# Mixture-of-experts block on one core: routing of the first batch ahead of the second batch's scan, rows freed by a copy of their token numbers, and the second batch's up sweep on VectorE

## The chip, the core and the metric

The kernel runs on one core of a Trainium2 chip. Its engines are TensorE (PE in the profile), VectorE (DVE), ScalarE (ACT), GpSimd (POOL) and SyncE (SP), which here only starts transfers. Each engine runs its own list of instructions in order and waits on semaphores. SP's transfers go over the hardware queue q1, GpSimd's indirect ones (scatters by a list of row numbers) over the software queue q0; both share the core's 16 DMA engines. The metric is the device time of one execution in microseconds (us).

## The reference

The input x has 2 batches of 512 tokens with 256 channels, all in float32. Two layers follow, each with a layer norm ahead and a layer norm behind, added to its input:

```python
# attention part, per batch
ct = concat([shifted, x], -1)                     # token before and token, 512 wide
xv = sigmoid(relu(ct @ W_act.T));  re, im = pairs of channels of xv
m = cummax(sqrt(re*re + im*im), axis=1)           # along the tokens
re, im = re / m, im / m
kv = associative_scan(complex product, (re, im), axis=1)
out = (kv @ W_val.T) * sigmoid(relu(ct @ W_rec.T)) ** 4
# expert part, over all 1024 tokens
w, idx = top_k(softmax(x @ gate_w.T), 6);  w = w / sum(w)      # 64 experts
y[t] = sum over the 6 of w * (silu(x[t] @ w1[e].T) @ w2[e].T)  # w1: 176 x 256
out = y + (silu(g) * u) @ shared_down.T           # shared: g, u of 352
```

## The kernel before

All engines' programs are written out by hand in `moe_block`; the order of an engine's work is the order of its block, and semaphores tie the blocks together. Tokens lie on 128 partitions in 8 chunks (NT), four (TB) for each batch.

**Attention.** Z holds real and imaginary parts with channels on partitions and a batch's 512 tokens along the free dimension. The running complex product is a tree: `level` with distances UP = (1, 2, 4, 8) is the up sweep, `scan_blocks` multiplies across blocks of 16, and `level` with UP reversed is the down sweep. A level over n pairs is four elementwise operations (L943 to L946 on VectorE, L437 to L440 on GpSimd): two of 2n elements and two of n. Ahead of it Z is scaled by the inverse running maximum (L1097 to L1101; on GpSimd `scale`, L427 to L431). For batch 0 VectorE does the first 13/16 of the tokens (CUT) and GpSimd the rest; batch 1's scaling and up sweep are on GpSimd alone, beside batch 0's down sweep and residual on VectorE, and its down sweep is shared. `kv_done` then releases the product with W_val on TensorE (`product_v`, L658), and `residual` on VectorE (L974 and on) multiplies by the gate, normalises, adds to x and normalises again. TensorE transposes the result (`turn`), VectorE and ScalarE copy the columns (`columns`, L991), and `logits` follows.

**Routing.** `choose` (from L1002) finds the top six of each token, TensorE's `rank` counts each token's place among its expert's rows, and `place` (to L1024) writes the slot numbers. Each expert has 1024 row slots in the DRAM tensor x_slots. GpSimd's `send` (L472) scatters 128 rows of 264 floats with one indirect transfer: 6 choices times 8 chunks are 48. A row carries its token's number beside its 256 values. Choice k = 5 is a token's lowest-numbered expert, so expert 0 needs only the sends of k = 5, expert 1 those of k = 4 too, and from expert 5 on all 48 are needed. `copy_rows` on ScalarE (L558) makes the six copies of the rows.

**Experts.** 64 experts and two extra blocks (for experts with over 128 rows) are worked off as 66 steps. SP loads the 128 rows of an expert (`load_rows`, L308) into one of eight buffers xg, and weights of two experts at a time (`load_pair`, L304; 128 x 1504 floats) into one of eight buffers. TensorE transposes the rows (L817), VectorE copies them (`take_rows`, L1145), TensorE forms the hidden layer (L799, L802), ScalarE applies silu (L607, L608), TensorE forms the output (L809, L810), VectorE copies it to one of eight buffers yS (`take_output`, L1152), and GpSimd scatters it to the DRAM tensor y_rows (L494), with the token numbers read from the row buffer xg. So the next rows go into a buffer only when the scatter of eight steps earlier has landed:

```python
sp.wait_ge(scat[s % 8], scattered(s))
load_rows(s + 8)
```

**Tail.** y_rows holds six results per token. Those of choices 5, 4 and 3 are loaded and added by VectorE with their weights (L1201), those of 2, 1 and 0 by TensorE with diagonal matrices of the weights (L870). VectorE adds the two (L1207), and the last layer norm and residual go pair by pair of chunks (L894 to L1194).

## Time and profile before

| | us |
|---|---|
| median of three runs | 331.31 (330.5 to 331.47) |
| the profiled execution | 331.7 |
| its span, first to last instruction | 330.0 |
| busy: TensorE | 247.4 (75%) |
| busy: VectorE | 173.2 (52%) |
| busy: GpSimd | 153.9 (47%) |
| busy: ScalarE | 109.1 (33%) |

The span is shorter than the execution's own time, since it leaves out start and end. The shares of busy time are means over stages with different limits: attention, then routing with the sends, then the experts, then the tail. What holds a stage is read from the chain of work that ended last and from the engines' timelines in that stage.

### The profile page before, as it was taken

To read this page: it belongs to the slowest core of one execution; us is meant where nothing else is said; L and a number is where in the kernel's file an instruction comes from. 1 tells how busy PE (TensorE), PEld (TensorE's weight loads), DVE (VectorE), ACT (ScalarE), POOL (GpSimd) and SP (SyncE) were. 2 spreads that over 40 slices of the span, in tenths; PEclk is the share of its full clock that TensorE was granted. 3 is DMA by queue.
4 is the path that set the end of the run, shared out by engine and by line. 5 is a ranking of instruction groups with operands and counts; after the bars stand their busy time and mean duration, and the time that the engine had idled before them with its cause. 6 is when DMAs were issued, how large, how long until landed. Compare 5 with 4: busy or idle time off the path is not lost.

```text
span 330.0 us, 4309 instructions
## 1 busy us (share of the span) xinstructions
PE 247.4 (75%) x1312; PEld 196.9 (60%) x1312; DVE 173.2 (52%) x500; ACT 109.1 (33%) x254; POOL 153.9 (47%) x205
## 2 busy tenths in 40 slices
PE   5749914937958996466987997999998957980680
PEld 5324803724617654455976996898786947970570
DVE  4359995779783860113655673343333321337495
ACT  3482580139527315111221221234333321230032
POOL 6018299206377777775483443444444331551000
PEclk9987985878795999579999999999999997996597
DMA  6999999940022323446778988889989864268922
GB/s 224 365 341 342 348 386 388 424 204 0 19 98 98 114 99 128 137 139 194 260 276 264 337 291 303 303 298 316 299 271 299 282 170 128 82 210 280 331 74 95
DMA packets 45511, 76.05 MB, mean 230 GB/s; under 512 B 4720, under 2 KB 37040, under 8 KB 45488
## 3 DMA queue, kind: packets, MB, share of 16 engines
q1 hardware_dynamic: 39920, 60.35, 55.8%
q0 software_dynamic: 5568, 15.42, 12.5%
q8 instruction: 12, 0.20, 0.2%
q14 instruction: 11, 0.09, 0.1%
HBM read 44.08 MB, written 31.67 MB: 230 GB/s over the span
## 4 chain that ended last, share of the span: by engine, by line
PE 33%; DMA 24%; DVE 16%; issue 12%; POOL 10%; ACT 2%; SPq 2%; POOLq 0%; ACTq 0%; DVEq 0%
DMA y_rows<-zbuf,early 11%; DMA early<-x_slots 9%; POOL x_slots L472 8%; PE bank L641 5%; PE bank L799 4%; PE bank L810 4%; PE bank L809 4%; PE bank L802 4%; DVE stats L894 3%; PE bank L658 3%; PE bank L649 3%; PE bank L817 2%; PE bank L870 2%; DMA rows<-y_rows 1%; POOL y_rows L494 1%
## 5 line engine op out<-in xcount | busy, mean ns | idle before, releaser
L494 POOL DMA_INDIRECT y_rows<-zbuf,early x64 | 61.4, 960 | 78.2 <-DVE zbuf L1152 76.0
L1152 DVE COPY zbuf<-bank 128x256 f32<-128x256 f32 x66 | 28.1, 425 | 77.3 <-PE bank L810 67.8
L607 ACT ACTIVATE hT<-bank 128x128 f32<-128x128 f32 x66 | 18.3, 277 | 120.7 <-PE bank L802 120.7
L472 POOL DMA_INDIRECT x_slots<-rows,slot_i x48 | 47.7, 995 | 19.5 <-issue 13.7
L799 PE MATMUL bank<-xT,w_sb 128*128 128x128 f32 x264 | 41.8, 283 | 4.2 <-issue 4.2
L1145 DVE COPY xT<-bank 128x256 f32<-128x256 f32 x66 | 27.6, 418 | 32.2 <-PE bank L817 32.1
L817 PE MATMUL bank<-ident,early 128*128 128x128 f32 x128 | 26.3, 287 | 21.7 <-DMA early<-x_slots 21.5
L802 PE MATMUL bank<-xT,w_sb 128*112 128x128 f32 x264 | 41.2, 280 | 0.0
L809 PE MATMUL bank<-w_sb,hT 128*128 128x256 f32 x132 | 40.9, 392 | 0.0
L810 PE MATMUL bank<-w_sb,hT_r 112*128 112x256 f32 x132 | 40.4, 388 | 0.0
L799 PEld LDWEIGHTS bank<-xT,w_sb 128*128 128x128 f32 x264 | 36.1, 198 | 4.4 <-issue 4.4
L817 PEld LDWEIGHTS bank<-ident,early 128*128 128x128 f32 x128 | 16.8, 144 | 33.9 <-DMA early<-x_slots 28.9
L802 PEld LDWEIGHTS bank<-xT,w_sb 128*112 128x112 f32 x264 | 35.0, 184 | 0.0
L810 PEld LDWEIGHTS bank<-w_sb,hT_r 112*128 112x128 f32 x132 | 26.0, 197 | 3.8
L689 PE MATMUL bank<-x2nT,sgu_sb 128*128 128x512 f32 (+1 forms) x48 | 24.6, 664 | 0.7 <-issue 0.7
L658 PE MATMUL bank<-wval_sb,zbuf 128*128 128x256 f32 x32 | 11.8, 540 | 14.2 <-issue 11.9
L870 PE MATMUL bank<-rows,hidT 128*128 128x256 f32 x48 | 12.8, 434 | 11.9 <-DMA rows<-y_rows 11.9
L641 PE MATMUL bank<-early,wact_sb 128*128 128x512 f32 x32 | 16.9, 689 | 6.3 <-ACT early L572 4.5
L809 PEld LDWEIGHTS bank<-w_sb,hT 128*128 128x128 f32 x132 | 20.6, 197 | 0.2 <-ACT hT_r L608 0.2
L870 PEld LDWEIGHTS bank<-rows,hidT 128*128 128x128 f32 x48 | 10.6, 223 | 14.1 <-issue 12.3
L503 ACT ACTIVATE rs<-ve 128x4 f32<-128x4 f32 (+1 forms) x10 | 2.0, 204 | 51.1 <-DVE ve L903 51.1
L658 PEld LDWEIGHTS bank<-wval_sb,zbuf 128*128 128x128 f32 x32 | 8.7, 282 | 16.4 <-issue 12.3
(173 smaller groups left out, 374.6 us busy)
## 6 DMA issues: line engine op xcount, KB each, us to landing
w_sb<-pairs SPq DMA_DIRECT2D x32, 752.0 KB, 6.5
x_slots<-hidT SPq DMA_DIRECT2D x8, 1056.0 KB, 12.7
early<-x_slots SPq DMA_DIRECT2D x64, 132.0 KB, 3.9
y_rows<-zeros SPq DMA_DIRECT2D x6, 1024.0 KB, 10.9
rows<-y_rows SPq DMA_DIRECT2D x3, 1024.0 KB, 6.1
rows<-y_rows SPq DMA_DIRECT2D x8, 384.0 KB, 6.5
x_sb<-x SPq DMA_DIRECT2D x4, 256.0 KB, 3.8
y_rows<-zbuf,early POOLq DMA_INDIRECT x64, 4.7
```

What stands on the lines that cost most here:

```text
L472: pool.indirect_dma_start(x_slots, bass.IndirectOffsetOnAxis(ap=slot_i[:, c, k:k + 1], axis=0), xrow[b][:, j, k, :], None).then_inc(sent[k ...
L494: pool.indirect_dma_start(y_rows, bass.IndirectOffsetOnAxis(ap=src.bitcast(U32), axis=0), yS[:, s % 8, :], None).then_inc(scat[s % 8], 16)
L641: mm = pe.matmul(bank[4 + 2 * b + m][:], wact_sb[:, k, m, :], xnT[:, k % KC, b, late:late + T], start=(k == 0), stop=(k == 2 * KC - 1))
L658: mm = pe.matmul(bank[4 + c // 2][:, C * (c % 2):C * (c % 2) + C], Z[:, m, b, P * (c % TB):P * (c % TB) + P], wval_sb[:, m, :], start=(m = ...
L799: pe.matmul(h_b[u][:, 0:P], w[:, PK * k + P * u:PK * k + P * u + P], xT[:, u, k, :], start=(k == 0), stop=(k == KC - 1))
L802: mm = pe.matmul(h_b[u][0:HALF + IR, P:2 * P], w[:, PK * k + 2 * P:PK * k + PK], xT[:, u, k, :], start=(k == 0), stop=(k == KC - 1))
L809: pe.matmul(y_b[u][:, 0:C], hT[:, u, :], w[:, PW2 + C * u:PW2 + C * u + C], start=True, stop=False)
L810: pe.matmul(y_b[u][:, 0:C], hT_r[0:HALF + IR, u, :], w[0:HALF + IR, PW2 + 2 * C:PW], start=False, stop=True).then_inc(y_ps, 1)
L817: mm = pe.transpose(x_b[s % 2][:, P * k:P * k + P], src[:, P * k:P * k + P], ident[:])
L870: mm = pe.matmul(sum_b[p][:, C * (c % 2):C * (c % 2) + C], diag[:, c, k, :], yb[c][:, k, :], start=(k == 0), stop=(k == LOW - 1))
L1145: dve.tensor_copy(xT[:, s % 2].rearrange("p k t -> p (k t)"), x_b[s % 2][:, 0:C]).then_inc(xT_done, 1)
L1152: dve.tensor_copy(yS[:, s % 8, :], y_b[s % 2][:, 0:C]).then_inc(y_done, 1)
```

## The change

- Batch 1's scaling and up sweep go from GpSimd to VectorE, behind batch 0's residual; its whole down sweep goes to VectorE too. Batch 1's running maximum follows batch 0's down sweep, and its inverse on ScalarE follows the gates.
- Batch 0's logits come ahead of the shared expert's first product, its ranks between that product's halves; `choose(0)` and `place(0)` stand between the levels of batch 1's up sweep. `send(0)` no longer waits for batch 1's scan; its 24 transfers count on a semaphore of their own, and `send` waits once, ahead of its loop.
- VectorE copies an expert's token numbers out of the row buffer (`token_i`), and SP reloads the buffer when that copy is done, not when the scatter has landed.
- Eight more places for weight pairs lie in the buffers rows0 and rows1 once these have been sent; pairs 8 to 11 are loaded after `send(0)`. The extra blocks' weights go into the buffer of the attention weights, and are loaded at step 12 instead of 50.
- y_rows is ordered by partition, then chunk, so that eight rows of a partition lie side by side. Choices 5 to 2 are loaded one by one, 1 and 0 in four transfers. For chunks 2 to 7 TensorE adds VectorE's part into PSUM, and statistics and norm read PSUM. TensorE runs ten and then five products with no use for the result between the last expert and the sums.

```diff
+        attw = sb("attw", [P, 8 * KC * P])
+        wact_sb = attw[:, 0:4 * KC * P].rearrange("p (k m c) -> p k m c", k=2 * KC, m=2)
+        wrec_sb = attw[:, 4 * KC * P:8 * KC * P].rearrange("p (k c) -> p k c", k=2 * KC)
+        wx = attw[:, 0:PW]
...
+        w_at = [w_sb[:, j, :] for j in range(RING)] + [r[:, PW * j:PW * j + PW] for r in (rows0, rows1) for j in range(4)]
+        token_i = sb("token_i", [P, 16], I32)
...
+        def home(q):
+
+            return q if q < 2 * RING else q % RING
+
+        def loaded(q):
+
+            return 16 * (1 + (q >= 2 * RING) + (q >= 3 * RING))
+
...
-            yr = y_rows[0:YTRASH].rearrange("(k c p) d -> p k c d", k=TOPK, c=NT)
+            yr = y_rows[0:YTRASH].rearrange("(k p c) d -> p k c d", k=TOPK, c=NT)
...
             def load_pair(q):
 
-                sp.dma_start(w_sb[:, q % RING, :], pairs[q]).then_inc(w_ld[q % RING], 16)
+                sp.dma_start(w_at[home(q)], pairs[q]).then_inc(w_ld[home(q)], 16)
...
+            sp.wait_ge(sent_first, 16 * TOPK * TB)
+            for q in range(RING, RING + 4):
+                load_pair(q)
+
             for s in range(8):
                 if s < TOPK:
-                    sp.wait_ge(sent[TOPK - 1 - s], 16 * NT)
+                    sp.wait_ge(sent[TOPK - 1 - s], 16 * TB)
                 load_rows(s)
...
             for s in range(E - 8):
-                if s == E - 2 * RING + 2:
+                if s == 12:
                     load_extra()
-                if s % 2 and s // 2 + RING < E // 2:
+                sp.wait_ge(token_done, s + 1)
+                load_rows(s + 8)
+                if s % 2 and s < RING:
+                    load_pair(s // 2 + RING + 4)
+                if s % 2 and RING <= s < 3 * RING:
+                    sp.wait_ge(y_ps, s + 1 - RING)
+                    load_pair(s // 2 + RING + 4)
+                if s % 2 and 4 * RING <= s < 6 * RING:
                     sp.wait_ge(y_ps, s + 1)
                     load_pair(s // 2 + RING)
-                sp.wait_ge(scat[s % 8], scattered(s))
-                load_rows(s + 8)
-
-            for s in range(NB - TOPK - 7, NB - TOPK):
+
+            for s in range(NB - TOPK - 8, NB - TOPK):
                 sp.wait_ge(scat[s % 8], scattered(s))
             for k in range(TOPK)[::-1]:
                 s = NB - 1 - k
                 sp.wait_ge(scat[s % 8], scattered(s))
-                if k >= LOW:
+                if k >= 2:
...
-            scale(1, 0)
-            for dist in UP:
-                level(1, 2 * dist - 1, dist)
...
-
-            pool.wait_ge(blocks_done, 1)
-            for dist in UP[::-1]:
-                level(1, CUT + dist - 1, dist)
...
-            pool.wait_ge(share_done, 3)
-            pool.wait_ge(kv_done, 2)
-            positions(1)
...
             def send(b):
 
+                pool.wait_ge(slot_done, b + 1)
+                pool.wait_ge(copies_done, TB * b + TB)
                 for k in range(TOPK)[::-1]:
                     for j in range(TB):
                         c = TB * b + j
-                        pool.wait_ge(copies_done, c + 1)
-                        pool.wait_ge(slot_done, b + 1)
                         pool.indirect_dma_start(x_slots, bass.IndirectOffsetOnAxis(
-                            ap=slot_i[:, c, k:k + 1], axis=0), xrow[b][:, j, k, :], None).then_inc(sent[k], 16)
+                            ap=slot_i[:, c, k:k + 1], axis=0), xrow[b][:, j, k, :], None).then_inc(sent[k] if b else sent_first, 16)
...
             send(0)
+            pool.wait_ge(kv_done, 2)
+            positions(1)
             pool.wait_ge(pos_done, 4)
...
-                if s == 8:
+                if s == 4:
...
                 pool.wait_ge(y_done, s + 1)
-                src = xz[:, s - X0, C:C + 1] if is_extra(s) else xg[:, expert(s) % 8, C:C + 1]
-                pool.indirect_dma_start(y_rows, bass.IndirectOffsetOnAxis(ap=src.bitcast(U32), axis=0),
+                pool.wait_ge(token_done, s + 1)
...
-            first_inv(1)
             gate_r(0)
             gate_r(1)
+            first_inv(1)
...
+                    copy_rows(0)
                     gate_r(2)
                     gate_r(3)
                     gate_silu(0)
-                    copy_rows(0)
...
+            KEEP = 10
...
-            gate_up(0)
             pe.wait_ge(w_in["gate"], 16)
             pe.wait_ge(y_mul, 2)
             logits(0)
+            gate_up(0, (0,))
+            pe.wait_ge(consts, 15)
+            rank(0)
+            gate_up(0, (1,))
             pe.wait_ge(kv_done, 2)
-            pe.wait_ge(share_done, 3)
             pe.wait_ge(z_th, 4)
             product_v(2)
-            pe.wait_ge(consts, 15)
-            rank(0)
             product_v(3)
...
+                return wx if is_extra(s) else w_at[home(expert(s) // 2)]
...
+            def add_rows(k, c, rows):
+
+                return pe.matmul(in_sum(c), diag[:, c, k, :], rows, start=(k == 2 and c % 2 == 0),
+                                 stop=(k == 0 and c == 1))
+
+            pe.wait_ge(h_done, 2 * NB)
+            for _ in range(KEEP):
+                pe.matmul(h_b[0][:], ident[:], x2nT[:, 0, 0:T], start=True, stop=True)
             pe.wait_ge(ext_done, 1)
...
+            pe.wait_ge(ya_in[LOW], 16)
+            for _ in range(KEEP // 2):
+                pe.matmul(h_b[0][:], ident[:], x2nT[:, 0, 0:T], start=True, stop=True)
+            pe.wait_ge(ya_in[2], 16)
+            for c in range(NT):
+                add_rows(2, c, ya[2][:, c, :])
             for p in range(4):
-                pe.wait_ge(yb_in[p], 32)
+                pe.wait_ge(yb_in[p], 16)
                 for c in (2 * p, 2 * p + 1):
-                    for k in range(LOW):
-                        mm = pe.matmul(sum_b[p][:, C * (c % 2):C * (c % 2) + C], diag[:, c, k, :], yb[c][:, k, :],
-                                       start=(k == 0), stop=(k == LOW - 1))
+                    for k in (1, 0):
+                        mm = add_rows(k, c, yb[:, k, c, :])
+                if p:
+                    pe.wait_ge(high_done, 1)
+                    pe.matmul(in_sum(2 * p), ident[:], work[:, 2 * p, :], start=False, stop=False)
+                    mm = pe.matmul(in_sum(2 * p + 1), ident[:], work[:, 2 * p + 1, :], start=False, stop=True)
                 mm.then_inc(sum_ps, 1)
...
             scan_blocks(0)
-            dve.wait_ge(z_sq, 4)
-            dve.tensor_scalar(Z[:, :, 1, :], Z[:, :, 1, :], 1.0, None, ALU.add).then_inc(z_plus, 1)
-            running_max(1)
             for dist in UP[::-1]:
                 level(0, 3 * dist - 1, T, dist)
             dve.tensor_copy(nt0[:, 0:1], nt0[:, 0:1]).then_inc(kv_done, 1)
+            dve.wait_ge(z_sq, 4)
+            running_max(1)
             residual(0)
+            dve.wait_ge(inv_act, 2)
+            dve.wait_ge(pk, 2)
+            m, v = mag2[:, 1, :], inv[:, 1, :]
+            link(dve.scalar_tensor_tensor(m, v, -0.5, v, ALU.mult, ALU.mult))
+            link(dve.tensor_tensor(m, m, peak[:, 1, :], ALU.mult))
             columns(0)
-            dve.wait_ge(share_done, 2)
+            link(dve.scalar_tensor_tensor(v, m, 1.5, v, ALU.add, ALU.mult))
+            for m in range(2):
+                mark(dve.scalar_tensor_tensor(Z[:, m, 1, :], Z[:, m, 1, :], 1.0, v, ALU.add, ALU.mult))
+            settle()
+            level(1, 2 * UP[0] - 1, T, UP[0])
+            choose(0)
+            level(1, 2 * UP[1] - 1, T, UP[1])
+            place(0)
+            for dist in UP[2:]:
+                level(1, 2 * dist - 1, T, dist)
             scan_blocks(1)
-            dve.tensor_copy(nt0[:, 0:1], nt0[:, 0:1]).then_inc(blocks_done, 1)
-            for dist in UP[::-1]:
-                level(1, 3 * dist - 1, CUT, dist)
+            level(1, 3 * UP[-1] - 1, T, UP[-1])
+            for dist in UP[-2::-1]:
+                level(1, 3 * dist - 1, T, dist)
             dve.tensor_copy(nt0[:, 0:1], nt0[:, 0:1]).then_inc(kv_done, 1)
-            choose(0)
-            place(0)
             dve.wait_ge(init_done, 16 * (E // 8 + TOPK + 1))
             gate_up(0)
...
+                src = xz[:, s - X0, C:C + 1] if is_extra(s) else xg[:, expert(s) % 8, C:C + 1]
+                dve.tensor_copy(token_i[:, s % 16:s % 16 + 1], src.bitcast(I32)).then_inc(token_done, 1)
...
                 settle()
+            dve.tensor_copy(nt0[:, 0:1], nt0[:, 0:1]).then_inc(high_done, 1)
             for p in range(4):
-                cs = slice(2 * p, 2 * p + 2)
                 dve.wait_ge(sum_ps, p + 1)
-                link(dve.tensor_tensor(work[:, cs, :], sum_b[p][:].rearrange("p (c d) -> p c d", c=2), work[:, cs, :],
-                                       ALU.add))
-                stats_of(work, (2 * p, 2 * p + 1))
+                if p == 0:
+                    link(dve.tensor_tensor(work[:, 0:2, :], sum_b[0][:].rearrange("p (c d) -> p c d", c=2),
+                                           work[:, 0:2, :], ALU.add))
+                stats_of(in_sum if p else in_work, (2 * p, 2 * p + 1))
```

## Rows read from the trace of the kernel before

**Rows 1.** The page's chain of work that ended last, shares by line

```profile
DMA y_rows<-zbuf,early 11%; DMA early<-x_slots 9%; POOL x_slots L472 8%; PE bank L641 5%; PE bank L799 4%; PE bank L810 4%; PE bank L809 4%; PE bank L802 4%; DVE stats L894 3%; PE bank L658 3%; PE bank L649 3%; PE bank L817 2%; PE bank L870 2%; DMA rows<-y_rows 1%; POOL y_rows L494 1%
```

**Rows 2.** Timeline, GpSimd: start, length, line, form, idle before and releaser

```profile
88.19 1.19 POOL L472 DMA_INDIRECT x_slots<-rows,slot_i  x1 [5.22 <-DVE slot_i L1024]
...
93.49 1.36 POOL L472 DMA_INDIRECT x_slots<-rows,slot_i  x1 [0.30 <-issue]
...
120.00 0.96 POOL L472 DMA_INDIRECT x_slots<-rows,slot_i  x1 [0.30 <-issue]
...
149.28 0.97 POOL L472 DMA_INDIRECT x_slots<-rows,slot_i  x1 [0.30 <-issue]
```

**Rows 3.** Timeline, VectorE, scans to slots

```profile
37.98 0.18 DVE L946 TENSOR_TENSOR zbuf<-rows 128x16 f32<-128x16 f32 x1
...
46.20 2.42 DVE L945 TENSOR_TENSOR zbuf<-rows 128x127 f32<-128x127 f32 x1
...
53.84 0.15 DVE L1112 COPY nt<-nt 128x1 f32<-128x1 f32 x1
...
60.66 0.69 DVE L974 TENSOR_TENSOR work<-bank,r 128x512 f32<-128x512 f32 x1 [1.02 <-PE bank L658]
...
71.42 0.69 DVE L991 COPY x2nT<-bank 128x512 f32<-128x512 f32 x1 [1.80 <-PE bank L634]
72.03 0.26 DVE L943 TENSOR_TENSOR rows<-zbuf 128x62 f32<-128x62 f32 x1
...
75.89 0.15 DVE L1117 COPY nt<-nt 128x1 f32<-128x1 f32 x1
...
81.84 0.15 DVE L1120 COPY nt<-nt 128x1 f32<-128x1 f32 x1
...
87.05 0.18 DVE L1024 TENSOR_SCALAR slot_i<-topk 128x24 uint32<-128x24 f32 x1
...
89.41 0.66 DVE L974 TENSOR_TENSOR work<-bank,r 128x512 f32<-128x512 f32 x1
...
93.32 0.69 DVE L983 TENSOR_TENSOR x_sb<-x_sb,work 128x512 f32<-128x512 f32 x1
...
105.71 0.42 DVE L1002 COPY below<-bank 128x256 f32<-128x256 f32 x1 [1.20 <-PE bank L667]
...
110.44 0.18 DVE L1024 TENSOR_SCALAR slot_i<-topk 128x24 uint32<-128x24 f32 x1
```

**Rows 4.** Timeline, TensorE: W_val products, transposes of experts' rows, last output

```profile
54.09 6.54 PE L658 MATMUL bank<-wval_sb,zbuf 128*128 128x256 f32 x16 [11.94 <-issue]
...
153.95 0.44 PE L817 MATMUL bank<-ident,early 128*128 128x128 f32 x2 [3.07 <-DMA early<-x_slots]
...
289.35 0.38 PE L817 MATMUL bank<-ident,early 128*128 128x128 f32 x2
...
291.32 0.38 PE L817 MATMUL bank<-ident,early 128*128 128x128 f32 x2
...
295.53 0.60 PE L810 MATMUL bank<-w_sb,hT_r 112*128 112x256 f32 x2
```

**Rows 5.** Windows: stretch, PE, PEld, DVE, ACT, POOL busy; PEclk, DMA share, GB/s

```profile
54.09:57.60 3.51, 3.51 (x8) 2.83 (x9) 0.00 (x0) 0.00 (x0) 3.35 (x6) 0.50 1.07 392
82.57:85.20 2.63, 2.63 (x10) 1.99 (x11) 1.59 (x13) 2.63 (x3) 0.40 (x2) 0.72 0.00 0
88.16:95.19 7.03, 7.03 (x17) 2.63 (x15) 6.38 (x23) 1.30 (x3) 5.48 (x6) 1.00 0.21 77
...
176.00:212.00 36.00, 32.20 (x224) 28.77 (x225) 19.29 (x43) 7.84 (x32) 15.27 (x16) 1.00 0.90 306
```

**Rows 6.** Timeline, SP's queue: transfers for the extra blocks, first and last of ten

```profile
265.12 1.47 SPq L323 DMA_DIRECT2D r<-x_slots  x2
...
271.83 0.34 SPq L334 DMA_DIRECT2D w_sb<-w2b  x1
```

**Rows 7.** Timeline, VectorE, the last sum of the tail

```profile
322.30 0.69 DVE L1207 TENSOR_TENSOR work<-bank,work 128x512 f32<-128x512 f32 x1
```

More of the change, by code:

```diff
@@ L88, in moe_block @@
         LOW = TOPK // 2
-        ya = {k: rows0[:, NT * C * n:NT * C * (n + 1)].rearrange("p (c d) -> p c d", c=NT)
-              for n, k in enumerate(range(LOW, TOPK))}
-        yb = [rows1[:, LOW * C * c:LOW * C * (c + 1)].rearrange("p (k d) -> p k d", k=LOW) for c in range(NT)]
+        ya = [r[:, NT * C * n:NT * C * (n + 1)].rearrange("p (c d) -> p c d", c=NT)
+              for r in (rows1, rows0) for n in range(LOW)]
+        yb = rows1[:, 0:2 * NT * C].rearrange("p (k c d) -> p k c d", k=2, c=NT)
         def scan_part(n, k):
@@ L213, in moe_block @@
         xg_in = [sem(f"xg_in{j}") for j in range(8)]
-        w_ld = [sem(f"w_ld{j}") for j in range(RING)]
+        w_ld = [sem(f"w_ld{j}") for j in range(2 * RING)]
         w_ext = [sem(f"w_ext{n}") for n in range(EXTRA)]
@@ L224, in moe_block @@
         scat = [sem(f"scat{j}") for j in range(8)]
-        ya_in = {k: sem(f"ya_in{k}") for k in ya}
+        ya_in = {k: sem(f"ya_in{k}") for k in range(2, TOPK)}
         yb_in = [sem(f"yb_in{p}") for p in range(4)]
@@ L228, in moe_block @@
         diag_done = sem("diag_done")
+        high_done = sem("high_done")
         sum_ps = sem("sum_ps")
@@ L350, in _ @@
                 sp.wait_ge(scat[s % 8], scattered(s))
-                if k >= LOW:
+                if k >= 2:
                     sp.dma_start(ya[k], yr[:, k]).then_inc(ya_in[k], 16)
-            for c in range(NT):
-                sp.dma_start(yb[c], yr[:, 0:LOW, c, :]).then_inc(yb_in[c // 2], 16)
+            for p in range(4):
+                sp.dma_start(yb[:, :, 2 * p:2 * p + 2, :], yr[:, 0:2, 2 * p:2 * p + 2, :]).then_inc(yb_in[p], 16)
             with sp.If(sp.value_load(ext_i[0:1, 2 * EXTRA:2 * EXTRA + 1], min_val=0, max_val=1)):
@@ L622, in _ @@
                 first_rsqrt(6 + p, 2 * p, 2)
-                normalise(6 + p, in_work, work, 2 * p, first=0, n=2)
+                normalise(6 + p, in_work, in_sum if p else in_work, 2 * p, first=0, n=2)
         @block.tensor
```

60 lines of the change are left out of this document (28 added, 32 removed).

## The prediction

> **What bounds the kernel now.** I read the chain of work that ended last first, because no engine is busy for more than three quarters of the span. Its shares by line [rows 1] name three things in the middle of the run: scatters of expert results, loads of expert rows, and GpSimd's 48 sends of rows to their slots. Then I read GpSimd's timeline [rows 2]: the sends run without a break from 88.19 to 149.28, one every 1.27 (the last 24 from 120.00 on). So between 88 and 150 nothing but the sends sets the time, although the second batch's slots, which the last 24 need, were ready at 110.62 (the last row of [rows 3]). Third, VectorE's timeline [rows 3] for what comes ahead of the first send: batch 0's down sweep from 38.16 to 53.84, its residual, batch 1's sweeps, choice and placing. A subtraction of 127 elements took 2.42 there, beside GpSimd's sweep of batch 1; without it a multiplication of 62 took 0.26. Last, TensorE [rows 4]: with all rows at hand it takes an expert every 1.97 (289.35 to 291.32). From the rows of expert 5 (153.95), the first that need every send, 60 such steps and the 4.8 from the last transpose (291.32) to the end of the last output (296.13) would end at 277.0. They ended at 296.13, so 19.1 of the expert loop is waiting. The tail from there to the end of the span is 33.9.
>
> The changed terms follow one path; I add them on the profile's own time axis.
>
> **Batch 0's scan.** The two VectorE steps for batch 1 leave, and GpSimd has nothing to do beside it. Batch 1's block scan shows VectorE nearly alone: five levels of 62, 60, 56, 48 and 32 elements from 72.03 to 75.89 [rows 3]. An operation of 512 elements took 0.69 (60.66) and one of 62 took 0.26 (72.03), so an element costs about 1 ns. A level of e elements has two operations of e and two of e/2, together 3e; for the five that is 0.77 of the 3.86, and the rest makes 0.62 a level. So a level costs about 0.62 + 0.003 e, and the down sweep of 62, 126, 254 and 510 elements 5.3. Above, bound it by batch 1's down sweep beside GpSimd's share (75.96 to 81.84 for 13/16 of the width), which scales to about 6.6. I take 5.5: the end moves from 53.84 to 43.7. The running maximum of batch 1, put behind it, runs under the matmuls that follow.
>
> **First product and residual.** The 16 matmul records took 6.54 after an idle stretch of 11.94 [rows 4]; the granted clock was 0.50 in the first half, the lower of the two levels, 1.2 GHz. The eight that came after a short idle, at 82.57, took 2.63 at a mean of 0.72, some of each level [rows 5]. All at 2.4 GHz the 16 would take about 3.5, half of the 7.03 that 16 of twice the columns took at 88.16, granted clock 1.00 [rows 5]. Here the engine is busy until 42.15, where its idle of 11.94 began, and idles under 2, so I take twice the middle row, 5.2 (bounds 3.5 and 6.54). The second residual multiplication starts at 43.9 + 5.2 = 49.1 instead of 60.66.
>
> **Slots of batch 0.** From that multiplication to the column copy is 10.8 (60.66 to 71.42, the last 1.8 a wait that takes the first two scaling steps). Logits now follow the columns directly, as they did for batch 1, where the choice began 16.3 after the multiplication (89.41 to 105.71): 65.4. VectorE meanwhile has the copy (0.7), three scaling steps of 512 elements (0.7 each) and the first level (0.62 + 0.003 x 512 = 2.2), ending at 64.9; they cost nothing by 0.5, and all above that would be late one for one. Choice and placing took 5.3 for batch 0, from 81.92 to 87.23, with 1.7 of waiting for the ranks; the second level (1.4) goes into that wait. Slots: 70.7; first send, 1.0 later as before [rows 2, 3], 71.7 instead of 88.19. The copies of the rows, moved ahead of the gates on ScalarE, are ready before.
>
> **The sweep that moves.** Behind the slots come levels of 128 and 64 elements (1.0 and 0.8), the block scan (3.9) and the down sweep (5.5): 81.9. Before, the end was 81.84 [rows 3]. So the move itself wins nothing: VectorE does in a row what GpSimd did beside it, and only the earlier start pays for that. Two things change around it. TensorE has idled some ten us by then, so its products go at the lower clock, as those of 54.09 did, 6.54 in all; the ranks, which sat between the two halves before, are gone. The second multiplication starts at about 88.8 instead of 89.41; I count 0.4 earlier. And the sweep now runs beside the sends.
>
> What that does, the rows show a little of: VectorE's addition of two SBUF tensors at 93.32 took its usual 0.69, while the send that began at 93.49 took 1.36 instead of 0.97 [rows 2, 3]. With 0.4 on each of some ten sends, the first 24 end at 71.7 + 31 + 4 = 107. That is 4 before batch 1's slots, so it is free; its cover is that gap. If it were gone each us would count.
>
> The Trainium skill speaks against this placement ("SBUF — State Buffer", Who interferes with whom): a VectorE instruction with two SBUF inputs and a GpSimd instruction that reads SBUF take one port pair in turn, and whoever comes second waits for the whole instruction. By that rule batch 0's scan gains as above, and the trace agrees (the 2.42 for 127 elements); for the new neighbours it gives the second and third rivals below. By the row of 93.49 the sum stays as it is; by the rule it is theirs.
>
> **Sends.** Batch 1's slots come at 110.62 − 0.4 = 110.2. GpSimd waits there, and so batch 1's chain, not GpSimd, is late next. Send 25 starts at 111.2 instead of 120.00: 8.8 earlier. The waits hoisted out of the loop could save at most the 0.30 ahead of each send, 7 in all; its releaser is “issue”, no wait that the profile shows [rows 2], so I take nothing.
>
> **Expert loop.** Expert 5 starts at 153.95 − 8.8 = 145.2. The row loads now wait for the token copy, which follows the transposes at once, not for a scatter's landing; a scatter is needed only eight experts (15.8) later. So I let all 19.1 of waiting go: end at 145.2 + 118.2 + 4.8 = 268.2. The 66 token copies of 0.15 (the one-element copies in [rows 3]) hide in VectorE's wait for each output; uncovered they are 9.9. Weights: twelve pairs are in before the loop and four follow in its first steps; the rest come in two runs of eight, one pair per two experts. SP's new wait for the first 24 sends stands ahead of row loads that need later sends anyway. In such a run 770 KB of weights (128 x 1504 floats), 270 of rows (2 x 128 x 264) and 262 of scatters (2 x 128 x 256) go in 3.94, 330 GB/s. The trace shows 306 GB/s at a share of 0.90 [rows 5], which at 1.00 is 340, so it fits, narrowly. The extra blocks' transfers held SP's queue from 265.12 to 272.17 [rows 6]; they now come at expert 12, ahead of the load of row 20, which TensorE needs 15.8 after expert 12. That leaves 8.7 for a landing, which took less than the 4.7 from the last send to expert 5's transposes [rows 2, 4].
>
> **Tail.** After the last output TensorE runs ten dummy products of 512 columns, 0.88 each (16 records, eight products, in 7.03 [rows 5]), waits for the rows of k = 3, five more, eight products of 256 (0.44), four for the first sum: 8.8 + 4.4 + 3.5 + 1.8, and about 0.5 between, is 19.0. Three further sums at six products each (2.6) put the last at 26.9. VectorE needs 7.7 from there (322.30 [rows 7] to 330.0), less the dropped addition 0.7: 33.9, as now. The better packing of the loads is covered by the dummies. The dummies follow TensorE's busiest stretch, so I count them at 2.4 GHz, as the eight of 88.16; each that ran at 1.2 GHz would cost 0.9 more. I take 0 for the tail, from −2 (the three additions dropped, 2.1, with no dummy in the way) to +3 (three or four of them at the lower clock).
>
> **Sum.** 268.2 + 33.9 = 302.1 of span. The profiled run took 331.7 for a span of 330.0, and the median of the runs is 0.4 below it: 302.1 + 1.7 − 0.4 = 303.4, forecast **303.5**.
>
> **Rivals.**
> *Rows late in the loop (0.17).* If transfers stay at 306 GB/s, two experts take 4.25 instead of 3.94 in both runs: 16 times 0.3 is 5; with SP's 7 uncovered as well 12. Time 308 to 315. For it: the share of 0.90; against: the loop needs such a rate only in two runs, far ahead of use.
> *The sends and the sweep hinder each other a little (0.10).* If the sends are held until the sweep ends at 81.9, 24 sends end at 113.5: 2.3 late. If VectorE loses half of each send's 0.97 over nine sends, 4.4. Time 305.5 to 310.
> *They hinder each other wholly: slower (0.02).* If every send held VectorE's two-input work for its whole 0.97 of 1.27, 11.2 of sweep would take 47: 36 late, time 339. It decides from 28 us of delay on. Against: the addition at 93.32 was not lengthened at all.
> *The loop keeps its waiting (0.03).* Were the token copy not what frees the rows (the result buffers waiting for scatters instead), the 19.1 stay: 322.6. Against: those are eight deep as well and waited for after the product.
> *Clock and tail kinder (0.08).* Products at full rate in both places (1.7 and 3.1), a shorter tail (2), or shorter gaps between the sends: 296 to 300.
>
> **Numbers.** The likeliest case has 0.60, with 300 to 307. The range 298 to 313 leaves out the kind end, the upper end of the first rival and the two heavy ones, about 0.15. A measurement can tell about 0.3%, 1 us here (the three runs spread over 1.0): faster 0.97, same 0.01, slower 0.02.
>
> **What would show it.** In the changed profile: the first product near 44 and its 16 records near 5.2; first send near 72; batch 1's end of scan near 82; a gap of some 4 to 8 on GpSimd ahead of send 25, near 111; transposes without waits on row loads after about 145, every 1.97; the last output near 268, and a tail of 34. It would be wrong if GpSimd showed no gap (the sends still bind), if loads of rows stood in the chain of work after expert 6, if VectorE's levels beside sends were far above 0.62 + 0.003 e, or if the dummy products ran at a granted clock of 0.50.

## The result, and the profile after

The changed kernel takes **305.21 us** (median of 10 runs, 303.87 to 307.81), the kernel before 331.45 beside it (326.52 to 333.17): a ratio of **0.928**, 95% interval 0.923 to 0.934. The forecast was 303.5, with 298 to 313 as range. Ratios leave out executions more than 1.5% above the fastest of their kernel, and the profiled one before (331.7) is among these, so that the two profiled executions lie further apart (27.0) than the ratio has it (some 24).

The profiled execution of the changed kernel took 304.7 with a span of 302.6, against 330.0 before: 27.4 less. Three stretches make it up. Expert 5's transposes start at 143.81 instead of 153.95 [rows 4]: 10.1. From there to the end of the last output it is 124.85 instead of 142.18: 17.3. The tail behind the last output is 33.9 as before.

VectorE in the changed kernel (start, us, line, what). It answers to [rows 3]: batch 0's scan ends at 43.88 instead of 53.84, the second residual multiplication is at 49.55 instead of 60.66, the slots follow at 70.81, batch 1's sweep ends at 82.73, its slots come at 108.83.

```profile
43.88 0.15 DVE L1144 COPY nt<-nt 128x1 f32<-128x1 f32 x1
...
49.55 0.69 DVE L1009 TENSOR_TENSOR work<-bank,r 128x512 f32<-128x512 f32 x1 [0.97 <-PE bank L676]
...
51.79 0.16 DVE L944 SCALAR_TENSOR_TENSOR nt<-rs 128x4 f32<-128x4 f32 x1 [0.27 <-ACT rs L521]
...
70.81 0.18 DVE L1059 TENSOR_SCALAR slot_i<-topk 128x24 uint32<-128x24 f32 x1
...
72.06 0.27 DVE L978 TENSOR_TENSOR rows<-zbuf 128x64 f32<-128x64 f32 x1
...
82.73 0.15 DVE L1168 COPY nt<-nt 128x1 f32<-128x1 f32 x1
...
88.31 0.69 DVE L1009 TENSOR_TENSOR work<-bank,r 128x512 f32<-128x512 f32 x1
...
108.83 0.18 DVE L1059 TENSOR_SCALAR slot_i<-topk 128x24 uint32<-128x24 f32 x1
```

GpSimd in the changed kernel, which answers to [rows 2]. The first send goes at 72.01 instead of 88.19; the 24th ends at 102.74; then GpSimd waits 6.57 for batch 1's slots, where it had no gap before. What sets send 25 now is batch 1's chain on VectorE and TensorE, no longer the sends.

```profile
72.01 1.18 POOL L488 DMA_INDIRECT x_slots<-rows,slot_i  x1 [35.74 <-issue]
...
82.44 1.09 POOL L488 DMA_INDIRECT x_slots<-rows,slot_i  x1 [0.30 <-issue]
...
94.03 1.12 POOL L488 DMA_INDIRECT x_slots<-rows,slot_i  x1 [0.31 <-issue]
...
101.78 0.96 POOL L488 DMA_INDIRECT x_slots<-rows,slot_i  x1 [0.31 <-issue]
...
109.78 1.00 POOL L488 DMA_INDIRECT x_slots<-rows,slot_i  x1 [6.57 <-DVE slot_i L1059]
...
139.11 0.97 POOL L488 DMA_INDIRECT x_slots<-rows,slot_i  x1 [0.30 <-issue]
```

TensorE in the changed kernel, for [rows 4]: the two products (L676), expert 5's transposes (143.81) and the two after it, the last output (L828), the dummy products (L872, L894) and the sums (L867). The step of expert 5 takes 3.55, the next 2.13, then 1.97 each without a wait for rows.

```profile
44.14 5.38 PE L676 MATMUL bank<-wval_sb,zbuf 128*128 128x256 f32 x16 [2.63 <-issue]
...
82.94 5.33 PE L676 MATMUL bank<-wval_sb,zbuf 128*128 128x256 f32 x16 [11.68 <-DVE nt L1168]
...
97.96 1.07 PE L652 MATMUL bank<-ident,rows 128*128 128x128 f32 x8 [2.82 <-DVE rows L955]
...
143.81 0.44 PE L835 MATMUL bank<-ident,early 128*128 128x128 f32 x2 [1.91 <-DMA early<-x_slots]
...
147.36 0.54 PE L835 MATMUL bank<-ident,early 128*128 128x128 f32 x2
...
149.49 0.38 PE L835 MATMUL bank<-ident,early 128*128 128x128 f32 x2
...
268.06 0.60 PE L828 MATMUL bank<-w_sb,hT_r 112*128 112x256 f32 x2
268.49 8.75 PE L872 MATMUL bank<-x2nT,ident 128*128 128x512 f32 x20
277.88 4.53 PE L894 MATMUL bank<-x2nT,ident 128*128 128x512 f32 x10 [0.64 <-DMA rows<-y_rows]
282.25 7.07 PE L867 MATMUL bank<-rows,hidT 128*128 128x256 f32 x32
```

Two stretches of the changed kernel (us; busy time of PE, PEld, DVE, ACT, POOL; granted clock; DMA share; GB/s): the last sends with experts 4 and 5, and the rest of the loop. In the first the clock is 0.70, in the second 1.00: expert 5's slow step has part of it at the lower level, after waits for rows that the sends hold back. The third line is whom TensorE waited for from 140 on (us, times, longest): only expert 5's own rows.

```profile
139.00:147.40 8.40, 6.49 (x29) 5.57 (x28) 3.00 (x8) 0.98 (x4) 3.88 (x4) 0.70 0.70 222
147.40:268.60 121.20, 121.20 (x858) 111.58 (x857) 61.47 (x202) 39.06 (x147) 61.61 (x66) 1.00 0.77 268
```

```profile
PE bank L835 <- DMA early<-x_slots: 1.9, 1, 1.9
```

### The profile page after: what moved, and what is told of

The parts are those of the page before. It is cut to its first block, busy times and chain, and to the rows that moved or that the text cites. A ratio compares the mean times of both kernels' runs of the same rounds, so it can differ in the third digit from the quotient of the medians.

```text
span 302.6 us, 4449 instructions
## 1 busy us (share of the span) xinstructions
PE 257.1 (85%) x1354; PEld 204.7 (68%) x1354; DVE 173.9 (57%) x583; ACT 106.3 (35%) x252; POOL 129.1 (43%) x166
## 3 DMA queue, kind: packets, MB, share of 16 engines
q0 software_dynamic: 5568, 15.42, 13.6%
## 4 chain that ended last, share of the span: by engine, by line
PE 25%; POOL 24%; issue 24%; DVE 16%; DMA 7%; ACT 3%; POOLq 0%; ACTq 0%; DVEq 0%
POOL y_rows L512 18%; POOL x_slots L488 7%; PE bank L659 5%; DVE stats L929 3%; PE bank L676 3%; DMA rows<-y_rows 3%; PE bank L667 3%; PE bank L685 2%; PE bank L707 2%; PE bank L867 2%; PE bank L894 1%; DMA y_rows<-zbuf,token_i 1%; DVE rows L978 1%; DVE mv L932 1%; PE bank L652 1%
## 5 line engine op out<-in xcount | busy, mean ns | idle before, releaser
L512 POOL DMA_INDIRECT y_rows<-zbuf,token_i x66 | 63.7, 966 | 63.7 <-DVE zbuf L1200 61.5
L1191 DVE COPY xT<-bank 128x256 f32<-128x256 f32 x66 | 27.4, 416 | 12.5 <-PE bank L835 12.5
L827 PE MATMUL bank<-w_sb,hT 128*128 128x256 f32 x96 | 29.8, 393 | 1.3 <-ACT hT_r L626 1.3
L817 PE MATMUL bank<-xT,w_sb 128*128 128x128 f32 x192 | 30.5, 283 | 0.4 <-DVE xT L1191 0.4
L820 PE MATMUL bank<-xT,w_sb 128*112 128x128 f32 x192 | 30.1, 282 | 0.0
L828 PE MATMUL bank<-w_sb,hT_r 112*128 112x256 f32 x96 | 29.6, 390 | 0.0
L817 PEld LDWEIGHTS bank<-xT,w_sb 128*128 128x128 f32 x192 | 26.4, 198 | 0.7 <-issue 0.6
L820 PEld LDWEIGHTS bank<-xT,w_sb 128*112 128x112 f32 x192 | 25.6, 186 | 0.0
L676 PE MATMUL bank<-wval_sb,zbuf 128*128 128x256 f32 x32 | 10.7, 508 | 14.3 <-DVE nt L1168 11.7
L659 PE MATMUL bank<-early,attw 128*128 128x512 f32 x32 | 16.6, 679 | 6.0 <-ACT early L590 4.5
L828 PEld LDWEIGHTS bank<-w_sb,hT_r 112*128 112x128 f32 x96 | 18.9, 197 | 2.7
L676 PEld LDWEIGHTS bank<-wval_sb,zbuf 128*128 128x128 f32 x32 | 8.3, 264 | 17.2 <-DVE nt L1168 12.5
L626 ACT ACTIVATE hT_r<-bank 48x128 f32<-48x128 f32 x66 | 17.5, 265 | 0.8
L707 PEld LDWEIGHTS bank<-x2nT,sgu_sb 128*128 128x128 f32 (+1 forms) x48 | 9.4, 205 | 10.2 <-issue 10.1
```

Of the source, the lines that this page charges most:

```text
L512: pool.indirect_dma_start(y_rows, bass.IndirectOffsetOnAxis(ap=token_i[:, s % 16:s % 16 + 1].bitcast(U32), axis=0), yS[:, s % 8, :], None) ...
L659: mm = pe.matmul(bank[4 + 2 * b + m][:], wact_sb[:, k, m, :], xnT[:, k % KC, b, late:late + T], start=(k == 0), stop=(k == 2 * KC - 1))
L676: mm = pe.matmul(bank[4 + c // 2][:, C * (c % 2):C * (c % 2) + C], Z[:, m, b, P * (c % TB):P * (c % TB) + P], wval_sb[:, m, :], start=(m = ...
L707: mm = pe.matmul(bank[2 * (n % 2) + g][0:rows, :], sgu_sb[:, k, IS * g + at:IS * g + at + rows], x2nT[:, k, T * half:T * half + T], start= ...
L817: pe.matmul(h_b[u][:, 0:P], w[:, PK * k + P * u:PK * k + P * u + P], xT[:, u, k, :], start=(k == 0), stop=(k == KC - 1))
L820: mm = pe.matmul(h_b[u][0:HALF + IR, P:2 * P], w[:, PK * k + 2 * P:PK * k + PK], xT[:, u, k, :], start=(k == 0), stop=(k == KC - 1))
```

## The experiments

Each is the changed kernel with the edit shown, of which the diffs give the main lines. Where segments of profiles are compared, the loop's waiting is the time from expert 5's transposes to the end of the last output, less the prediction's 118.2 and 4.8: 19.1 before, 1.9 in the changed kernel.

**The sweep on GpSimd, beside batch 0's residual.**

```diff
 # GpSimd, after batch 1's magnitudes
+            scale(1, 0)
+            for dist in UP:
+                level(1, 2 * dist - 1, dist)
...
 # VectorE
-            level(1, 2 * UP[0] - 1, T, UP[0])
...
+            dve.wait_ge(share_done, 2)
             scan_blocks(1)
```

> The changed kernel with batch 1's scaling and up sweep put back on GpSimd, started behind batch 0's down sweep (the running maximum stays there); everything else as changed. Theory (batch 1's own chain of scan, product, residual and slots is what send 25 waits for, and the move of the sweep wins nothing by itself): GpSimd sweeps from 46 to about 65 beside the residual, VectorE has only choice, placing, block scan and down sweep behind the columns, so batch 1's scan ends near 80.5 instead of 82.7, send 25 comes 2 us earlier, the time is about 303 (302 to 304). Rival (the two engines hinder each other, and that is what the move is for): the residual beside the sweep gets 2 to 4 us longer, scan end 83 to 86, time 305 to 309.

Measured: 309.12 (308.14 to 310.64), ratio 0.940 (0.933 to 0.946): some 4 slower than the changed kernel. That is the rival's direction, just above its 305 to 309, and the residual is 6.4 longer instead of 2 to 4. VectorE's residual in this kernel, and the GpSimd operation beside its first row:

```profile
50.65 2.15 DVE L948 SCALAR_TENSOR_TENSOR nt<-rs 128x4 f32<-128x4 f32 x1 [0.27 <-ACT rs L525]
52.83 0.16 DVE L949 TENSOR_TENSOR nt<-nt,ve 128x4 f32<-128x4 f32 x1
53.03 1.12 DVE L950 SCALAR_TENSOR_TENSOR rstd<-nt,rs 128x4 f32<-128x4 f32 x1
...
56.46 1.09 DVE L1022 TENSOR_TENSOR x_sb<-x_sb,work 128x512 f32<-128x512 f32 x1
```

```profile
50.43 2.35 POOL L460 TENSOR_TENSOR zbuf<-zbuf,rows 128x1024 f32<-128x1024 f32 x1
```

An operation on four elements, 0.16 in the changed kernel, takes 2.15 and ends at 52.80, with GpSimd's 128x1024 multiplication (52.78). The stretch from the second multiplication to the last normalisation is 15.3 here (47.85 to 63.19) and 9.0 there (49.55 to 58.51). The first send goes at 76.20, the scan ends at 84.83. These 2.1 are half of the 4.0 by which expert 5 starts later (147.80); the other half is a second product of 6.30 instead of 5.33 and transposes of 1.94 instead of 1.07 behind it, which the repeated run below has without this edit. So VectorE wins nothing by giving the sweep away: what it saves in its own work, it waits for GpSimd's. The Trainium skill has this as a rule ("SBUF — State Buffer", Who interferes with whom): a VectorE instruction with two SBUF inputs and a GpSimd one that reads SBUF share a port pair, held for a whole instruction. This trace agrees, with the 2.15 beside the 2.35.

**The sweep on GpSimd, beside batch 0's down sweep**, where it stood before: to the edit of the run above come these lines.

```diff
             scan_blocks(0)
+            dve.wait_ge(z_sq, 4)
+            dve.tensor_scalar(Z[:, :, 1, :], Z[:, :, 1, :], 1.0, None, ALU.add).then_inc(z_plus, 1)
+            running_max(1)
             for dist in UP[::-1]:
...
             gate_z(1)
+            first_inv(1)
             gate_r(0)
             gate_r(1)
-            first_inv(1)
```

> As the run with the sweep on GpSimd, but with batch 1's running maximum, its addition and its inverse ahead of batch 0's down sweep, as before, so that GpSimd sweeps beside batch 0's down sweep. Theory (the ten us that batch 0's scan won come mostly from having no GpSimd sweep beside it): batch 0's scan ends near 53 instead of 43.9, batch 1's slots come 8 to 9 us later, and the sends with them: 312 to 315. Rival (they come from the two VectorE steps that moved away): the scan ends at 45.8, and the time is 304 to 307.

Measured: 313.91 (312.7 to 316.61), ratio 0.953 (0.948 to 0.958), as the theory said. The slow subtraction is back on VectorE and batch 0's scan ends at 53.79, as before the change; the first send goes at 83.22, and send 25 at 121.09 after a gap of 6.20, so 11.3 later than in the changed kernel instead of 8 to 9.

```profile
46.16 2.42 DVE L984 TENSOR_TENSOR zbuf<-rows 128x127 f32<-128x127 f32 x1
```

**Rows that wait for the scatter.**

```diff
-                sp.wait_ge(token_done, s + 1)
+                sp.wait_ge(scat[s % 8], scattered(s))
                 load_rows(s + 8)
```

> The changed kernel, with SP's row load of step s + 8 waiting for the scatter of step s again instead of for the copy of its token numbers. Theory (that wait is what held the expert loop): the loop gets its 15 to 19 us of waiting back, time 320 to 324. Rival (the loop went smooth because half of the weights are in ahead of it and the engines of the transfers are less crowded): at most 3 us, 305 to 308.

Measured: 314.42, 316.34, 321.72 and 322.03. By the lower two, of which the first was profiled, it is 10 slower than the changed kernel, not 15 to 19. In the profile the loop's waiting is 11.9 (144.20 to 279.05), so 10.0 more. Transposes wait for rows again (whom TensorE waited for, us, times, longest; after 140), and the row loads wait for scatters on SyncE's queue:

```profile
PE bank L835 <- DMA early<-x_slots: 9.6, 6, 3.6
```

```profile
SPq L330 <- DMA y_rows<-zbuf,token_i: 77.5, 38, 7.6
```

The mechanism is as predicted; the wait on the scatter alone is, by this profile, a good half of the 17.3.

**Eight places for pairs.**

```diff
-            return q if q < 2 * RING else q % RING
+            return q % RING
...
-            sp.wait_ge(sent_first, 16 * TOPK * TB)
-            for q in range(RING, RING + 4):
-                load_pair(q)
...
```

> The changed kernel with eight places for weight pairs instead of sixteen: 8 pairs ahead of the loop, the other 24 one by one when a place comes free, as before; rows still wait only for the token copy. Theory (weights were never late, the early release of rows is enough): 304.5 to 307. Rival (without the extra places the transfers run at 330 GB/s through 48 experts, above the 306 seen, and rows come late): 310 to 317, with waits on row loads in the loop.

Measured: 306.99 (306.45 to 310.14), ratio 0.931 (0.926 to 0.936). The loop's waiting is 3.1 (146.13 to 272.20): 1.2 more, the theory's size; 2.3 of the 3.7 between the two profiles' spans lies ahead of expert 5. The edit takes only four transfers of weights out of that stretch, and the second product takes 6.41 there instead of 5.33 (the repeated run below shows that it varies without any edit).

**No dummy products.**

```diff
-            KEEP = 10
+            KEEP = 0
```

> No dummy products at all behind the last expert output; everything else as changed. Theory (the prediction's tail: the dummies keep TensorE's clock at the upper level, and the second five stand about 2 us in the way): without them TensorE idles from about 268.7 until the rows of k = 3 and the pairs land near 281.8, its twelve products of 256 columns ahead of the first sum then go at the lower clock (0.88 instead of 0.44 each, the last four of them on the path: 1.8 more), and so do part of the eighteen behind it (up to 6, of which VectorE's work hides some), while the 2 in the way are gone: time +1 to +5 over the changed kernel, 306.5 to 310. Rival (the dummies keep nothing that matters): the 2 in the way are simply won, 302.5 to 304.

Measured: 305.7 (304.44 to 307.32), ratio 0.932 (0.925 to 0.939): neither of the two. TensorE starts its sums 11.6 after the last output instead of 13.6, for the dummies no longer stand there, but needs 9.21 for the 32 records instead of 7.07: the granted clock in the first 4.6 is 0.54. The tail is 34.1, with dummies 33.9. What they keep and what they cost cancel.

```profile
282.70 9.21 PE L867 MATMUL bank<-rows,hidT 128*128 128x256 f32 x32 [11.60 <-DMA rows<-y_rows]
```

```profile
282.70:287.30 4.60, 4.60 (x12) 3.74 (x13) 1.24 (x4) 0.00 (x0) 0.00 (x0) 0.54 0.97 364
```

**Two dummy products in the second set instead of five.**

```diff
-            for _ in range(KEEP // 2):
+            for _ in range(KEEP // 5):
```

> The second set of dummy products cut from five to two; else as changed. Theory: the first pair of output rows lands near 281.8, while the second five end at 282.3, and the eight products for k = 2 (3.5) stand behind them; three dummies fewer let the first sum end about 2 earlier, 285.6 instead of 287.6, and VectorE's tail of 15 follows it: time 302.5 to 304 against 305.2. Rival (the rows, and not the dummies, release the first sum, or the clock falls without them): no change to +1.5, 305 to 307.

Measured: 304.02 (303.04 to 305.1), ratio 0.927 (0.921 to 0.933). The sums stay at the upper level (7.17) and start when their rows land; the tail is 32.0, so 1.9 shorter, as the theory had it. The times alone don't tell it from the changed kernel, since the intervals of the two ratios overlap. Half a microsecond of waiting for the rows is left, and the sums start 11.5 after the last output, as with no dummies (11.6), so still fewer would not let them start earlier.

```profile
278.18 1.96 PE L894 MATMUL bank<-x2nT,ident 128*128 128x512 f32 x4 [0.56 <-DMA rows<-y_rows]
280.58 7.17 PE L867 MATMUL bank<-rows,hidT 128*128 128x256 f32 x32 [0.45 <-DMA rows<-y_rows]
```

**The old order of the result rows.**

```diff
-            yr = y_rows[0:YTRASH].rearrange("(k p c) d -> p k c d", k=TOPK, c=NT)
+            yr = y_rows[0:YTRASH].rearrange("(k c p) d -> p k c d", k=TOPK, c=NT)
...
-                sp.dma_start(yb[:, :, 2 * p:2 * p + 2, :], yr[:, 0:2, 2 * p:2 * p + 2, :]).then_inc(yb_in[p], 16)
+                for k in range(2):
+                    sp.dma_start(yb[:, k, 2 * p:2 * p + 2, :], yr[:, k, 2 * p:2 * p + 2, :]).then_inc(yb_in[p], 16)
...
```

> The rows of the experts' results in their old order (row number by block and partition instead of by partition and block), so that each read behind the loop is of 1 KB pieces instead of longer ones, and the loads of k = 1 and 0 as eight of 256 KB; everything else as changed. Theory (the prediction's term: the better packing is covered by the dummies): 0 to +2 over the changed kernel, 305 to 307.3. Rival (the packing is what pays for the tail): the last 4.7 MB at a lower rate, 20 to 30 % longer on 13 us of loads, +3 to +4: 308 to 309.5.

Measured: 306.44 (305.2 to 306.87), ratio 0.934 (0.928 to 0.939). The tail is 34.2 instead of 33.9; the second dummies wait 1.00 for the rows of k = 3 instead of 0.64. The theory's 0 to 2 holds: the packing is nearly all covered. It was tried with the five dummies; with two it may be worth more, which no run shows.

```profile
280.05 4.53 PE L895 MATMUL bank<-x2nT,ident 128*128 128x512 f32 x10 [1.00 <-DMA rows<-y_rows]
```

**Ranks ahead of group 0's products, with two dummies.** Group 0's products are the shared expert's first (`gate_up`).

```diff
-            gate_up(0, (0,))
             pe.wait_ge(consts, 15)
             rank(0)
-            gate_up(0, (1,))
+            gate_up(0)
...
-            for _ in range(KEEP // 2):
+            for _ in range(KEEP // 5):
```

> The five changes, with two dummy products in the second set as in the run before the last, and the first batch's ranks on TensorE ahead of all of expert group 0's products instead of between their halves. Theory: place() stops waiting for the second half of those products; VectorE does the second sweep level inside that wait anyhow, so the slots of batch 0 come 0 to 0.8 earlier, and since the sends of batch 0 end 6 before they are needed, only the sweep's end (82.7) and with it batch 1's slots move: 0.3 to 0.8. Together with the shorter dummies 302 to 303.8. Rival: the ranks wait for the mask, idle TensorE stands behind them and the products of group 0 come later and slow, so that batch 1's chain is late by 1 to 2: 304 to 306.

Measured: 303.15 (302.19 to 303.8), ratio 0.924 (0.918 to 0.929), the fastest by its median. The theory's reason for the order did not hold: from the end of the mask to the slots it is 3.0 here (67.84 to 70.88) and 3.1 in the changed kernel (67.91 to 70.99), since VectorE's second sweep level fills that wait either way. TensorE, which had work there, now idles for the mask. The tail (32.0) is that of the two dummies. By the medians the run is 0.9 faster than that with two dummies alone, but the intervals overlap. What the order does show is on TensorE: group 0's products end later, and the second product follows 8.73 of idling instead of 11.6 to 12.5 and takes 5.26. Whether the order gives that, or the luck of one execution, stays open.

```profile
67.99 0.37 PE L716 MATMUL bank<-mask,tri 128*128 128x256 bf16 x1 [2.55 <-DVE mask L1044]
```

**The changed kernel again**, beside the next two.

> The changed kernel once more, beside the next two runs on the same chip. 304.5 to 306.5, a ratio to the kernel before of 0.922 to 0.934; what two of its profiles differ by in the expert loop is what a single profile can't tell.

Measured: 306.54 (305.2 to 307.1), ratio 0.925 (0.921 to 0.929); the span of its profile is 304.5, 1.9 more. From expert 5 on the two profiles agree (124.84 and 124.85 to the end of the last output). The difference is in TensorE's clock between batch 1's scan and its slots: the second product takes 6.28 instead of 5.33 (granted clock 0.59 instead of 0.69), the transposes behind it 1.94 instead of 1.07 (0.50 instead of 1.00), and send 25 goes at 111.50 instead of 109.78. Of the ten profiles with this sweep (all here but the first two), three have the product at 5.26 to 5.42 (the changed kernel's first, the ranks' and that of the loop's old order), seven at 6.28 to 6.73; but for the ranks' run the edit in question lies elsewhere. What TensorE did before is not the same in the two groups. In the changed kernel's first profile and that of the old order the first four products of group 0 took 3.73 (1.88 at the upper level), and the idling ahead of the second product was 11.68 and 11.60; in the seven they took 3.16 to 3.52, and the idling was 11.91 to 12.46. So where the clock rose later in group 0's products, the engine idled less and the next product was shorter; no run was made to test this.

```profile
82.77 6.28 PE L676 MATMUL bank<-wval_sb,zbuf 128*128 128x256 f32 x16 [12.46 <-DVE nt L1168]
...
98.68 1.94 PE L652 MATMUL bank<-ident,rows 128*128 128x128 f32 x8 [2.76 <-DVE rows L955]
```

**ScalarE's row copies behind the gates again.**

```diff
                 if b == 0:
-                    copy_rows(0)
                     gate_r(2)
                     gate_r(3)
                     gate_silu(0)
+                    copy_rows(0)
```

> ScalarE's four copies of the first batch's rows behind its gates again (61.7 to 66.4 now; they would then follow the first SiLU, which ended near 75); else as changed. Theory (the sends of the first batch have a cover: they end 6 before the slots of the second are ready): the first send comes near 76.3 instead of 72.0, GpSimd's gap ahead of send 25 shrinks from 6.6 to about 2.3, and the time stays: 304.5 to 306.5. Rival (the sends still bind, as in the kernel before): 4 later, 308 to 310.

Measured: 306.54 (305.1 to 307.05), ratio 0.925 (0.921 to 0.929), the same as the changed kernel beside it. The first send is 5.5 later than there (71.76), and the gap ahead of send 25 shrinks to 3.75:

```profile
77.27 1.19 POOL L488 DMA_INDIRECT x_slots<-rows,slot_i  x1 [41.68 <-ACT rows L576]
...
112.35 1.00 POOL L488 DMA_INDIRECT x_slots<-rows,slot_i  x1 [3.75 <-DVE slot_i L1059]
```

So the first 24 sends have a cover, and moving the copies up earns nothing by itself. The run tells a second thing: here the first half of VectorE's sweep has no send beside it. Its VectorE rows:

```profile
70.88 0.18 DVE L1059 TENSOR_SCALAR slot_i<-topk 128x24 uint32<-128x24 f32 x1
...
72.13 0.27 DVE L978 TENSOR_TENSOR rows<-zbuf 128x64 f32<-128x64 f32 x1
...
82.74 0.15 DVE L1168 COPY nt<-nt 128x1 f32<-128x1 f32 x1
```

The subtraction of 64 elements takes 0.27 without a send beside it and 0.27 with one, and from the slots to the end of the sweep it is 11.9 with sends from 77.27 on and 11.9 with sends from 72.01 on. Sends don't slow the sweep.

**The loop's old order whole**: the two edits of the loop above together, and the extra blocks' transfers late again; a pair's load stands ahead of the wait for rows, as before.

```diff
-                if s == 12:
+                if s == E - 2 * RING + 2:
                     load_extra()
...
-                sp.wait_ge(token_done, s + 1)
+                sp.wait_ge(scat[s % 8], scattered(s))
                 load_rows(s + 8)
```

> SyncE's whole old order in the expert loop: eight places for pairs of weights, loads of rows that wait for the scatter of their place, the extra blocks' transfers ahead of the load of row 54; else as changed. Theory (the prediction's sum let all 19.1 of waiting go by these three edits together; the scatter's wait alone cost about 10 in its one undisturbed profile and the places 1 to 3): expert 5 starts as in the changed kernel, near 144, and the last output ends 15 to 19 later: 320 to 324. Rival (part of the 19.1 was bound to the later start of the sends or to where the weights stood, and went with those): the scatter's wait is nearly all of it, 8 to 12 later: 313 to 317.

Measured: 320.94 as median (316.67 to 324.94), ratio 0.964 (0.958 to 0.970), against 0.925 beside it: 12.9 slower by the ratios (0.039 of 331.36), so between theory and rival. Expert 5 starts at 143.85, as the theory had it. So the loop's edits give some 13 of the 17.3, some 10 of them by the one wait on the scatter. What holds the other 4 is open. This run keeps the earlier start and the separate places of the extra blocks' weights, and those weren't taken back one by one. And the 17.3 rests on one execution of the kernel before: with the wait on the scatter the times spread by 6.7 before and by 8.3 here, while those of the changed kernel spread by 3.9; so a part of the 4 may be that one execution's.

## Why the prediction was right, and where its terms were off

The sum 8.8 + 19.1 + 0 = 27.9 was measured as 10.1 + 17.3 + 0 = 27.4. By its steps:

**Batch 0's scan**, 43.7: 43.88. **First product** 5.2, multiplication at 49.1: 5.38 and 49.55. **Slots** 70.7 and first send 71.7: 70.99 and 72.01. These held within half a microsecond. The product's 5.2 is the commoner value: of the ten profiles eight have it at 5.11 to 5.38, two at 3.69, near the lower bound.

**The sweep that moves** ends at 82.73, predicted 81.9. “So the move itself wins nothing” held against the old time of 81.84, but is no general truth: the runs with the sweep on GpSimd were 4 and 9 slower. Beside batch 0's down sweep and beside its residual the sweep on GpSimd lengthens VectorE's work by more than it takes off it.

**Second product.** Taken at 6.54, it was 5.33 in the profiled execution and 6.28 to 6.73 in seven of the ten profiles. So the estimate is near the commoner value, and this profile was on the kind side: the slots came at 109.01 instead of 110.2, although the sweep ended 0.8 late.

**Sends beside the sweep** is the term that failed: 0.4 on each of some ten, from the one row of 1.36 [rows 2]. Measured: 0.96 to 1.09 for the eight that followed the first during the sweep, 0.03 each on average (the longest send beside the sweep in any run was one of 1.34, with the old row copies). The first 24 end at 102.74, not 107. It cost nothing, since the gap covers it, and the row-copy run shows that even 5 more do. With it fall the two rivals of mutual hindrance. The section of the Trainium skill cited above adds that a two-input addition takes only the pair's read side while making descriptors needs the write side, which it calls inferred; the equal 11.9 of both sweeps agrees. With that sentence the section fits the placement, which the prediction took it to speak against.

**Sends.** Send 25 goes at 109.78, predicted 111.2, after a gap of 6.57, predicted 4 to 8. In the repeated run the gap is 8.63, with the 24th send's end at 102.39. The 0.30 between sends stayed, as said: hoisting the waits earned nothing.

**Expert loop.** Of the 19.1 of waiting, 1.9 stays, most of it the lower clock in expert 5's step (3.55 instead of 1.97), which the prediction left out. The rows come without a wait afterwards, the extra blocks' transfers included. The rate of transfers was no limit either: of the six slices of the profile's page between 144 and 189 five show 344 to 407 GB/s, above the 306 of the first rival and the 340 worked out for a share of 1.00. The step that names the token wait as what frees the rows is right; that it and the other two edits let all of the 19.1 go is not shown: alone it is about 10, the loop's edits together some 13.

**Tail.** 33.9, as predicted, with the first sum 19.0 behind the last output as worked out. But the 0 hides two effects that cancel: five dummies stand 2 in the way of the first sum, and without any the sums lose 2.1 to the lower clock.

**Sum.** The span came out at 302.6 for 302.1. That it is so close is in part luck: a start of expert 5 that came 1.3 earlier than the sum had it, mostly by the kind second product, nearly cancels a loop that was 1.9 longer. In the repeated run expert 5 starts at 145.56, near the predicted 145.2, and the span is 304.5. The other 1.2 of the 1.7 by which the time missed is what lies around the span: the profiled execution took 2.1 more than its span instead of 1.7, and the median is 0.5 above it instead of 0.4 below.

## What to carry to other kernels

Before work is put on GpSimd beside VectorE, look which VectorE operations would run next to it: here a four-element operation in a chain took nearly as long (2.15) as GpSimd's longest (2.35), so that one engine in a row beat two side by side. A buffer should be freed by the step that reads it last, not by the transfer that happens to come behind that step: that wait alone was about 10 us. Products that only keep TensorE's clock up should end where the next data lands: here the tail was 33.9 with five in the second set, 32.0 with two, and 34.1 with none at all.

## What the runs showed of the hardware that was not expected

VectorE's instructions on four elements took 2.15, 1.12 and 1.19 beside GpSimd's two-tensor operations instead of 0.16, while its statistics of 256 elements stayed at 0.75 for two. One with a single tensor as input, a TENSOR_SCALAR of four elements, took 0.74 instead of 0.17 (from 49.64 on) and ended with the GpSimd operation beside it. GpSimd's sends, against that, did not slow VectorE's two-input operations (0.27 for 64 elements with and without). And the same 16 matmuls took 5.33 and 5.42 after 11.68 and 11.60 of idling, but 6.28 to 6.73 after 11.91 to 12.46, in executions whose program is the same up to there or nearly so: with the transposes behind them, about 2 us of this kernel's time.
